# Eight-core conditioned transformer chain: attention output projection in token rows, and five steps moved in the order of work

### Which function is being tuned?

```python
# layer 0: RMS norm scaled by cond, GELU-gated up product, rounding to 255 levels, down product, + x
# layer 1:
a_alpha = (t @ attn_alpha_w.T)[:, None, :]
x = x + a_alpha * _attention(_ada_rmsnorm(x, t, attn_gamma_w, attn_beta_w), W_q, W_k, W_v, W_o)
f_alpha = (t @ ffn_alpha_w.T)[:, None, :]
x = x + f_alpha * _swiglu(_ada_rmsnorm(x, t, ffn_gamma_w, ffn_beta_w), gate_w, hidden_w, out_w, out_b)
# _ada_rmsnorm: gamma * x * rsqrt(mean(x*x) + eps) + beta, gamma and beta from t = cond
# _attention: 16 heads of 16, softmax(scale * q k^T) v, then o @ W_o.T
# _swiglu: silu(x @ gate_w.T) * (x @ hidden_w.T) @ out_w.T + out_b
# layer 2: layer norm, weight, bias, + tanh(cond @ lin_w.T + lin_b), weight, bias again
# layer 3: per sequence adapter weights from cond (hypernetwork, 2 x 128 x 256 x 64 weights):
Wd_b = Wd + ((h_lang @ Wdd.T + bdd) * 0.1).reshape(B, BN, D)
Wu_b = Wu + ((h_lang @ Wdu.T + bdu) * 0.1).reshape(B, D, BN)
x = x + relu(x @ Wd_b^T + bd) @ Wu_b^T + bu
```

### Which lines change?

Five parts. (1) The output projection takes the attention output as the stationary side and W_o as the moving one, so its sums are token rows; b_scale multiplies them by rows of alpha (nat_a), b_residual adds y_t to X, and both transposes back (b_turn_back) are gone. Block 0's scale, residual and squares stand in round 6 of DVE, ahead of its shift of round 7, instead of in rounds 6 and 7. (2) The rows of alpha need nat_cols of 24 columns instead of 16, so natural_columns and natural_turn stand in stage A, the copy nat_rows on ACT after squares(1), the DRAM store on the sync queue; nat_a comes in by two broadcast loads (512 KB together by the elements that they write) between two hypernetwork pieces. b_turn(0) waits for nat_rows. (3) Hypernetwork piece 9 is used in round 6 instead of 7; pieces 12 to 15 are used at M = 1, 3, 5, 6 instead of 0, 1, 3, 5. (4) The first up product (M = 0) goes by passes: all products of h_hi with both weight parts first, then those of h_lo, and only these wait for h_lo. (5) attend(6) is issued ahead of c_turn(0).

```diff
-N_FA, N_BIAS = range(2)
-NAT = 2 * NB
+N_FA, N_BIAS, N_AA = range(3)
+NAT = 3 * NB
 C_NORM, C_AG, C_AB, C_AA, C_FG, C_FB, C_FA, C_LIN = range(8)
...
-HYPER_AT_B, HYPER_AT_C = {b: 3 + b for b in range(1, NB)}, {0: 12, 1: 13, 3: 14, 5: 15}
+HYPER_AT_B, HYPER_AT_C = {b: 3 + b for b in range(1, NB)}, {1: 12, 3: 13, 5: 14, 6: 15}
 HY_ROOMS = 4
...
             "ring_pad", [("ring", [P, SLOTS, PIECE], F32)], [("wd", [P, NB, D], F32), ("wu", [P, NB, D], F32)])
-        (wa_hi, wa_lo), (km1, q1, o0, o1, hy_more, nat), (base_in,) = shared(
+        (wa_hi, wa_lo), (km1, q1, o0, o1, hy_more, nat, nat_a), (base_in,) = shared(
             "up_pad",
...
             [("km1", [P, 2, DC * BS, L], F32), ("q1", [P, DC * BS, 2, L], F32)]
-            + [(n, [P, DC, BT], F32) for n in ("o0", "o1")] + [("hy_more", [P, 2, 2, 512], F32), ("nat", [P, TILES, 2, D], F32)],
+            + [(n, [P, DC, BT], F32) for n in ("o0", "o1")] + [("hy_more", [P, 2, 2, 512], F32), ("nat", [P, TILES, 2, D], F32), ("nat_a", [P, TILES, D], F32)],
             [("base_in", [P, 4, D], F32)])
...
                 load_ffn(1)
+                sp.wait_ge(nat_rows_made, 1)
+                sp.dma_start(nat_dram, nat_rows[0:NAT, :]).then_inc(nat_st, 16)
                 load_hyper(6)
...
                     load_hyper(2 * i + 4)
+                    if i == 2:
+                        sp.wait_ge(nat_st, 16)
+                        for s in range(2):
+                            rows = nat_dram[(4 + s) * TILES:(5 + s) * TILES].rearrange("r d -> (r d)")
+                            sp.dma_start(nat_a[s * L:(s + 1) * L].rearrange("p t d -> p (t d)"),
+                                         rows.unsqueeze(0).to_broadcast([L, TILES * D])).then_inc(nat_a_ld, 16)
                     load_hyper(2 * i + 5)
...
                 sp.dma_start(base_in[:, :, :], w_base).then_inc(base_ld, 16)
-                sp.wait_ge(nat_st, 16)
                 for s in range(2):
...
                     def columns(kind, c):
-                        return nat_cols[:, c].rearrange("p (s t k) -> p k t s", s=2, t=TILES)[:, kind]
+                        if kind == N_AA:
+                            return nat_cols[:, c, 2 * NB:].rearrange("p (s t) -> p t s", s=2)
+                        return nat_cols[:, c, 0:2 * NB].rearrange("p (s t k) -> p k t s", s=2, t=TILES)[:, kind]
...
                         pool.tensor_copy(columns(N_FA, c), by_tile(C_FA, c)).then_inc(cols_made, 1)
+                        pool.tensor_copy(columns(N_AA, c), by_tile(C_AA, c)).then_inc(cols_made, 1)
                         pool.tensor_scalar(columns(N_BIAS, c), by_tile(C_FA, c), out_b[:, c:c + 1], None, ALU.mult).then_inc(cols_made, 1)
...
                 pool.memset(v_bd[:, :, :, :, :].rearrange("p a b c d -> p (a b c d)"), 0.0).then_inc(v_zero, 1)
+                natural_columns()
                 rsqrt_b(0)
                 rsqrt_b(1)
-                natural_columns()
...
                 squares(1, sq_made)
+                act.wait_ge(nat_turned, 1)
+                act.activation(nat_rows[0:NAT, :], bank_t[0:NAT, 0:D], ACT.Identity).then_inc(nat_rows_made, 1)
                 gelu_of(2, 3)
...
                         turned_out(b - 1)
-                    if b == 7:
-                        hyper_out(HYPER_AT_B[6])
                     exponent(b)
...
                         values_out(1)
-                    if b not in (0, 6):
+                    if b > 0:
                         hyper_out(HYPER_AT_B[b])
-                    if b == 2:
-                        act.wait_ge(nat_turned, 1)
-                        act.activation(nat_rows[0:NAT, :], bank_t[0:NAT, 0:D], ACT.Identity).then_inc(nat_rows_made, 1)
-                        act.wait_ge(nat_rows_made, 1)
-                        act.dma_start(nat_dram, nat_rows[0:NAT, :]).then_inc(nat_st, 16)
                     if b < 6:
...
                     dve.wait_ge(proj_done, g + 1)
-                    wait(dve, b_y_turned, g)
-                    dve.tensor_tensor(y_t[:, :, :].rearrange("p c (b l) -> p c b l", l=L),
-                                      bank_g[:, :].rearrange("p (c b l) -> p c b l", c=DC, l=L),
-                                      CT[:, C_AA, :, g * BS:(g + 1) * BS].unsqueeze(3).to_broadcast([P, DC, BS, L]),
+                    if g == 0:
+                        dve.wait_ge(nat_a_ld, 2 * 16)
+                    else:
+                        dve.wait_ge(b_resid_done, g)
+                    dve.tensor_tensor(y_t[:, :, :], bank_g[:, :].rearrange("p (i d) -> p i d", d=D), nat_a[:, 2 * g:2 * g + 2],
                                       ALU.mult).then_inc(b_yt_made, 1)
...
                     xs = X[:, 2 * g:2 * g + 2]
-                    dve.wait_ge(b_y_turned, g + 1)
-                    dve.tensor_tensor(xs, bank_t[:, :].rearrange("p (i d) -> p i d", d=D), xs, ALU.add).then_inc(b_resid_done, 1)
+                    dve.wait_ge(b_yt_made, g + 1)
+                    dve.tensor_tensor(xs, xs, y_t[:, :, :], ALU.add).then_inc(b_resid_done, 1)
...
                 for b in range(NB):
-                    if b == 7:
-                        b_residual(0)
-                        last_squares(0)
                     shift(b)
...
                         b_scale(0)
+                        b_residual(0)
+                        last_squares(0)
                     if b in (3, 5):
...
                     if T == 0:
-                        dve.wait_ge(b_y_turned, BLOCKS)
+                        dve.wait_ge(b_resid_done, BLOCKS)
                         dve.wait_ge(nat_ld, 2 * 16)
...
-                def turn_back():
-                    for i in range(2):
-                        for c in range(DC):
-                            ins = pe.transpose(bank_t[:, i * D + c * P:i * D + (c + 1) * P], y_t[:, c, i * P:(i + 1) * P], ident[:, :])
-                    return ins
-
                 def project(g, which):
...
                         pe.wait_ge(n_hg_made, 1)
+                    else:
+                        pe.wait_ge(nat_rows_made, 1)
                     turn_block(g).then_inc(n_turned, 1)
...
                         pe.wait_ge(b_yt_made, 1)
-                    for o in range(DC):
+                    for i in range(2):
                         for c in range(DC):
-                            ins = pe.matmul(bank_g[:, o * BT:(o + 1) * BT], wb[:, 3, c, o * P:(o + 1) * P],
-                                            attended[g][:, c], start=(c == 0), stop=(c == DC - 1))
+                            ins = pe.matmul(bank_g[:, i * D:(i + 1) * D], attended[g][:, c, i * P:(i + 1) * P], wb[:, 3, c],
+                                            start=(c == 0), stop=(c == DC - 1))
                     ins.then_inc(proj_done, 1)
-                def b_turn_back(g):
-                    pe.wait_ge(b_yt_made, g + 1)
-                    if g == 0:
-                        pe.wait_ge(nat_rows_made, 1)
-                    else:
-                        pe.wait_ge(n_hg_made, BLOCKS + 1)
-                    turn_back().then_inc(b_y_turned, 1)
-
                 def natural_turn():
-                    pe.wait_ge(cols_made, 2 * DC)
-                    pe.wait_ge(n_hg_made, BLOCKS)
+                    pe.wait_ge(cols_made, 3 * DC)
+                    pe.wait_ge(a_h_made, DC * TILES)
                     for c in range(DC):
...
                     pe.wait_ge(n_xn_made, 2 * (norm_index("C", g) + 1))
-                    pe.wait_ge(b_resid_done, g + 1)
+                    pe.wait_ge(n_hg_made, BLOCKS + g)
                     turn_block(g).then_inc(n_turned, 1)
...
                         pe.wait_ge(n_hi_made, g + 1)
-                        pe.wait_ge(n_lo_made, g + 1)
                     if M == 0:
...
                     wait(pe, c_prod_done, M - 1)
+                    if M == 0:
+                        for rank, (w, a) in enumerate(((wc_hi, h_hi), (wc_lo, h_hi), (wc_hi, h_lo))):
+                            if rank == 2:
+                                pe.wait_ge(n_lo_made, 1)
+                            for which in range(2):
+                                for c in range(DC):
+                                    ins = pe.matmul(c_u[0][:, which * BT:(which + 1) * BT],
+                                                    w[:, which].rearrange("p (c f) -> p c f", c=DC)[:, c, cols], a[0][:, c],
+                                                    start=(rank == which == c == 0), stop=(rank == 2 and which == 1 and c == DC - 1))
+                        ins.then_inc(c_up_done, 1)
+                        return
+                    if m == 0:
+                        pe.wait_ge(n_lo_made, g + 1)
                     for which in range(2):
...
                 a_down(1)
+                natural_turn()
                 up(2, 3)
...
                     score(b)
-                    if b == 7:
-                        b_turn_back(0)
                     if b == 0:
...
                         turn_probs(b - 1)
```

(13 more changed lines are left out.)

### What did one profiled run look like?

One profiled execution on the slowest core, in us unless ns is written; L12 is line 12 of the kernel. 1 busy time (PEld: TensorE's weight loads), 2 busy tenths in 40 slices (PEclk: granted clock), 3 DMA queues, 4 the chain that ended last, 5 costly groups with the idle time before them and its releaser, 6 DMA issues.

```text
span 138.6 us, 3015 instructions; the slowest of 8 cores (136.2 to 138.6 us)
## 1 busy us (share of the span) xinstructions
PE 129.6 (93%) x1146; PEld 95.0 (69%) x1146; DVE 85.0 (61%) x182; ACT 80.9 (58%) x169; POOL 53.2 (38%) x76
## 2 busy tenths in 40 slices
PE   6969999999999999999998988999999999999892
PEld 2337786857545785677466646488979899999670
DVE  0077877599698148655385777361635539997730
ACT  4078673994559879885995367452334343334551
POOL 4054987000110005697298010232255458750500
PEclk9999999999999999999999999999999999999999
DMA  3699999994999999999999979999943692000012
GB/s 65 122 385 270 257 296 400 312 336 165 293 239 303 296 371 331 300 369 329 380 322 298 326 177 371 246 261 316 204 130 57 178 341 93 2 0 0 17 66 76
DMA packets 9263, 32.23 MB, mean 232 GB/s; under 512 B 1360, under 2 KB 4192, under 8 KB 6432
## 3 DMA queue, kind: packets, MB, share of 16 engines
q1 hardware_dynamic: 8928, 31.49, 73.7%
q10 hardware_dynamic: 320, 0.54, 1.8%
HBM read 29.39 MB, written 2.64 MB: 231 GB/s over the span
## 4 chain that ended last, share of the span: by engine, by line
PE 64%; ACT 11%; DVE 7%; DMA 7%; POOL 5%; issue 4%; SPq 1%; ACTq 0%; DVEq 0%
PE bank_h L1181 8%; DMA ring<-w_up 7%; PE bank_pair L76 4%; PE bank_pair L78 3%; PE bank_pair L77 3%; PE bank_g L1296 3%; PE bank_g L1201 3%; PE bank_u L1201 3%; PE bank_p L1258 2%; PE bank_pair L1248 2%; PE bank_p L76 2%; PE bank_o L76 2%; PE bank_p L78 2%; PE bank_p L77 2%; PE bank_o L78 2%
## 5 line engine op out<-in xcount | busy, mean ns | idle before, releaser
L499 POOL TENSOR_TENSOR act_lo<-act_f,act_hi 128x256 fp32r<-128x256 f32 x15 | 12.0, 802 | 25.5 <-ACT act_hi L726 25.5
L1181 PE MATMUL bank_h<-ring,small 128*32 128x512 f32 x128 | 16.9, 601 | 0.5 <-ACT hy_out L570 0.5
L491 POOL TENSOR_TENSOR wc_lo<-wc_raw,wc_hi 128x1024 fp32r<-128x1024 f32 x6 | 14.1, 2364 | 4.9 <-ACT wc_hi L577 3.8
L411 POOL TENSOR_SCALAR mean_sq<-sumsq 128x2 f32<-128x2 f32 x6 | 1.5, 246 | 33.0 <-ACT xn L527 32.5
L726 ACT ACTIVATE act_hi<-act_f 128x256 fp32r<-128x256 f32 x16 | 6.7, 418 | 11.5 <-DVE act_f L1000 11.5
L938 DVE TENSOR_REDUCE s_max<-bank_pair 128x8 f32<-128x512 f32 x8 | 5.5, 690 | 8.1 <-PE bank_pair L1248 8.0
L76 PE MATMUL bank_pair<-h_hi,wc_hi 128*128 128x256 f32 x32 | 9.4, 292 | 0.8 <-issue 0.8
L76 PE MATMUL bank_p<-h_hi,wc_hi 128*128 128x256 f32 x32 | 9.2, 288 | 0.1
L78 PE MATMUL bank_p<-h_hi,wc_lo 128*128 128x256 f32 x32 | 8.9, 279 | 0.0
L77 PE MATMUL bank_p<-h_lo,wc_hi 128*128 128x256 f32 x32 | 8.9, 279 | 0.0
L77 PE MATMUL bank_pair<-h_lo,wc_hi 128*128 128x256 f32 x32 | 8.9, 278 | 0.0
(11 more groups left out here) (245 smaller groups left out, 389.8 us busy)
## 6 DMA issues: line engine op xcount, KB each, us to landing
ring<-w_hyper SPq DMA_DIRECT2D x16, 1024.0 KB, 12.1
wc_raw<-w_ffn SPq DMA_DIRECT2D x3, 1024.0 KB, 12.9
ring<-w_up SPq DMA_DIRECT2D x3, 512.0 KB, 10.1
ring<-w_down SPq DMA_DIRECT2D x1, 1024.0 KB, 15.2
wb<-w_attn SPq DMA_DIRECT2D x1, 1024.0 KB, 17.8
adapter_weights<-hy_out SPq DMA_DIRECT2D x16, 64.0 KB, 9.8
adapter_weights<-hy_more SPq DMA_DIRECT2D x16, 64.0 KB, 9.6
nat<-natural_rows SPq DMA_DIRECT2D x2, 512.0 KB, 12.9
```

The lines of the kernel that those rows point to most:

```text
L491: pool.tensor_tensor(wc_lo[:, i, cols], wc_raw[:, i, cols], wc_hi[:, i, cols].bitcast(F32), ALU.subtract).then_inc(ffn_lo_made, 1)
L499: pool.tensor_tensor(act_lo[:, m], act_f[:, m % 2], act_hi[:, m].bitcast(F32), ALU.subtract).then_inc(act_lo_made, 1)
L1181: ins = pe.matmul(bank_h[32 * j:32 * (j + 1), :], cond2[:, :], slot_of(HYPER_PIECE[k])[:, j * 512:(j + 1) * 512], start=True, stop=True)
```

### How long did it take before?

| | before |
| --- | --- |
| time, median of 3 runs | 139.73 us (139.63 to 139.96) |
| profiled execution: own time | 140.41 us |
| its span, slowest core (3) | 138.6 us; cores 136.2 to 138.6 |
| PE busy | 129.6 us (93%) |
| DVE, ACT, POOL busy | 85.0, 80.9, 53.2 us |
| PE busy from 73 to 85 us | 10.24 of 12.00 us |
| PE busy from 85 to 112 us | 26.80 of 27.00 us |
| PE busy from 112 to 128 us | 15.81 of 16.00 us |
| granted TensorE clock in these | 1.00 |
| DMA share from 73 to 85, 85 to 112 us | 0.91, 0.80 |
| issue to landing, a piece of hypernetwork weights | median 12.1 us |
| issue to landing, nat | 12.3 and 13.4 us |
| wd, wu: last issue, issue to landing | 107.6 us, 5.3 to 9.7 us |
| first use of wd, wu on DVE | 117.1, 119.9 us |

### What was expected?

TensorE was taken as the bound where the change acts. Stage C 1.1 us earlier, plus 0.44 for block 1's transposes, minus 0.1 in stage A, gives 1.4 us: 139.7 becomes 138.3 us, range 137.6 to 139.3.

### Faster or slower?

New time over old: 0.9877, so faster.

| | before | after |
| --- | --- | --- |
| time, median | 139.84 us (139.63 to 140.08) | 138.31 us (138.05 to 138.47) |
| ratio | | 0.9877 (95%: 0.984 to 0.9914) |
| span of the slowest core | 138.6 us | 136.6 us |
| PE busy | 129.6 us (93%) | 129.2 us (95%) |

What follows compares the result with a forecast made beforehand.

Steps and rivals of the forecast that it cites:

- TensorE is the bound where the change acts: Stage C: TensorE busy 26.80 of 27.00 us, then 15.81 of 16.00, so time falls by work removed and idle time closed.
- The transposes of block 1: Stage C: removing block 1's transposes back saves 0.44 us of pure TensorE time.
- The residual starts 0.7 us earlier, of which 0.4 reach the norm: Ahead of stage C: without transposes back the residual starts right behind the scale; about 0.4 of 0.7 us reach the norm.
- By passes the first up product starts 0.6 to 0.7 us earlier: Start of stage C: the first up product needs only the split's 0.63 us after h_hi's start, not 1.46.
- Moving the last four pieces changes no work: Hypernetwork pieces 12 to 15, used later in stage C: no work changes, no time booked.
- 0.1 us net for nat_rows in stage A: Stage A: the 0.36 us copy precedes a gelu on ScalarE; small transpose and copy leave round 2; net cost 0.1 us.
- The strongest way to a slower kernel: Alpha load and later pieces delay a ring piece or wd, or stage A awaits nat_cols: 140.1 us; chance of slower 0.10.
- The rival reading: Link and stage C: time follows TensorE's work, so without the passes the link stays within 0.1 us of 9.06; no chance given.

### Why was the prediction right, and which of its steps were not?

The forecast was 138.3 us by 1.4 us saved; measured were 138.31 us and 1.5 us (ratio 0.9877, 95% 0.984 to 0.9914). The main cause: 1.89 us came out between block 0's output projection and stage D (53.31 to 51.42 us, medians over the cores), half of it TensorE work that is gone (the transposes back), half TensorE's idle time in the same stretch (1.6 us before, 0.7 after), and 0.25 us were given back in stage A, which leaves 1.65 us by stretches. The link below is the stretch from block 0's output projection to the first up product; the turn is the transposing of block 0's normalised rows within it. The total was right, partly by luck, as its parts were not sized as they turned out:

- **"TensorE is the bound where the change acts": right.** The transposes of block 1, 0.44 us in the trace, were booked at 0.44; stage C fell by 0.53 us. With four unread transposes put back there, it rose by exactly 0.44 us.
- **"The residual starts 0.7 us earlier, of which 0.4 reach the norm": right in size, by luck, and the norm was not what held TensorE.** The normalisation started 0.34 us earlier (5.90 to 5.56 us after the projection's start). The prediction laid the missing 0.3 to a hypernetwork piece and the order on DVE; the trace has 0.35 of it on GpSimd, in the reciprocal square root (see the last section). And in the kernel before the normalised rows were ready about 0.3 us ahead of the turn, up to which TensorE was busy. The turn came 0.59 us earlier (6.82 to 6.23 us) as TensorE had less to do and one wait less ahead of it. With token rows and early alpha rows alone, the link went from 10.42 to 9.80 us while TensorE's idle time in link and stage C stayed at 1.5 us, so this part paid as work taken off, and hardly as a wait closed. Of the 1.76 us of idle time that the prediction read between 73 and 85 us, 0.54 stood on the profiled core alone, and 0.49 ahead of a hypernetwork piece, which is no link of the chain that it named. In the kernel before the residual read bank_t, where the transposes back had put the rows, and had to wait for them. The Trainium skill, "TensorE: Matmul & The Clock Gate", Part 4 (PE-mode transpose), says that a transpose's output lands in PSUM and needs a DVE copy behind it. The trace agrees in that a DVE pass read bank_t, but this pass was the residual addition itself: what went away was transposes and hand-overs (0.71 us from scale to residual), and no DVE pass.
- **"By passes the first up product starts 0.6 to 0.7 us earlier": right, a little small.** Taking the passes out of the changed kernel lengthened the link by 0.80 us (ratio 0.993 instead of 0.988, with intervals that overlap), with a wait of 1.09 us for h_lo. From the turn to the first up product it took 2.83 us in every kernel with the passes and 3.60 to 3.65 us in every one without.
- **"Moving the last four pieces changes no work", and so was given no price: this step missed.** It changes no work, but with pieces 9 and 12 to 15 put back the kernel lost 0.92 us of the 1.89 (link 9.06 to 9.40, stage C 42.36 to 42.94; ratio 0.9955 instead of 0.9877). With the last four alone put back the link stayed at 9.04 us and stage C rose to 43.10, so 0.34 us belong to piece 9 and the rest to the last four. The cause is a bank. Each piece's product needs bank_h, which ScalarE's copy of the previous piece must have emptied. Pieces 9 and 10 stood in round 7 with one short attention product between them. Piece 12 followed piece 11 after one more such product and the first up product, and the copy of piece 11 stands behind a 1.28 us table load. TensorE waited 0.42 to 0.49 us at each of the two places. The row for the first of these waits was in the trace of before (0.49 us ahead of the piece at 80.25 us). In that kernel the second was hidden: the first up product waited for h_lo, and by its end the copy was done.
- **The parts do not add.** The chain was closed at one place only to wait at the next. With the pieces where they were, passes and attend(6) together gained nothing (52.34 us against 52.32 for link and stage C): the passes took 0.8 us out behind the turn, attend(6) ahead of the turn put it off by 0.42 (6.15 to 6.57 us), and 0.44 came back as the wait for bank_h in stage C. Without the passes, moved pieces and attend(6) gained 0.13 (52.19); all together gained 0.90 (51.42). I had added 0.65 for the passes alone. That the sum fitted is luck in part, as the misses are small and partly cancel: passes, pieces and attend(6) give 0.90 us jointly where 0.65 were booked, token rows 0.99 where 0.84 were booked, and stage A costs 0.25 where 0.1 was booked.
- **"0.1 us net for nat_rows in stage A": too small.** The stretch from the first a_down to the first keys product grew by 0.25 us on every core, and nothing came back in round 2, where small transpose and copy used to stand: rounds 0 to 6 took 31.42 us before and 31.43 after. There the keys product followed a condition on DVE, so what was taken out had stood in a wait. The term priced only the copy, and it was the small transpose that cost: it stands ahead of an up product, which ended 0.21 to 0.23 us later on every core. The gelu behind it, ahead of which the copy (0.36 us) now stands, started 0.26 to 0.27 us later, so the copy added at most 0.05. No run takes the two apart; this is read from the traces.
- **The strongest way to a slower kernel did not come.** The added alpha rows landed 13.9 and 14.9 us after their issue, ahead of their use. On the profiled core wd's first load was issued at 106.6 us and landed 5.3 us later, and DVE used it first at 115.1 us. The fear was not empty, though: on two cores of the changed kernel a product waited 0.22 and 0.28 us for its ring piece, which did not lengthen the link (9.05 and 9.06 us). Three of the six variants had such waits too, of 0.2 to 0.9 us on two or three cores each, and where the last four pieces were put back, one of 0.81 us lengthened stage C on its core. The kernel before had none. Whether the alpha load brings them, no run shows.

The rival reading, that the time simply follows TensorE's work, is refuted: the same products in three-pass order made the link 0.80 us longer. Two sizes are open: what attend(6) ahead of the turn is worth at full clock, and up to 0.2 us of stage C in the run with only the last four pieces put back.

### What carries over to other kernels?

A filler job moved to another place has a price even if it changes no work: ask who must empty its accumulator bank, and what stands ahead of that copy on the copying engine (here a table load). When a serial chain is shortened, look for the wait that lies just under the one that goes away; changes that were worth 0.0 and 0.1 us in parts gave 0.9 us together here. Work taken out of a place where the engine waited anyway gives nothing back, and the same work costs time where it is put into a chain: here the small transpose and the copy, 0.38 and 0.36 us long, gave back nothing in round 2 and cost 0.25 us in stage A.

### What was not expected of the hardware?

GpSimd's reciprocal square root of block 0's norm started later behind the small instruction ahead of it. Timelines of GpSimd, first of the kernel before, then of the changed one:

```profile
79.22 0.19 POOL L411 TENSOR_SCALAR mean_sq<-sumsq 128x2 f32<-128x2 f32 x1 [3.23 <-ACT xn L527]
79.57 0.72 POOL L414 TENSOR_TENSOR rstd<-mean_sq,minus_half 128x2 f32<-128x2 f32 x1
```

```profile
78.63 0.19 POOL L418 TENSOR_SCALAR mean_sq<-sumsq 128x2 f32<-128x2 f32 x1 [1.86 <-ACT xn L537]
79.33 0.69 POOL L421 TENSOR_TENSOR rstd<-mean_sq,minus_half 128x2 f32<-128x2 f32 x1 [0.51 <-POOL mean_sq L418]
```

From start to start it is 0.35 us before and 0.70 us after, on all eight cores, while the same pair of block 1 takes 0.34 us in both. All variants of the changed kernel show it (0.67 to 0.70 us), whatever their order around it. The cause is open. It took back 0.35 of the 0.7 us that the norm would have been earlier, but TensorE was busy until 0.09 us before the turn, so at most a small part of it lay in the time.

With pieces 12 to 15 put back, one execution had four cores at a mean granted clock of 0.83 and four at 0.997 or more. The link took 10.11 us on the first and 9.04 on the others, and stage C 47.76 and 43.10; the waits of TensorE inside the link were gone at the lower clock (0.00 us of idle time there, 0.34 on the others).
